# Shifting the maxima on GpSimd for one four-head exponential, with a smaller first load and new instruction orders

### What is the reference?

```python
# x: (16, 128, 128); per sequence: one subject, one domain id, one time step, (16, 128, 128) attention bias
x = rotate(x, theta, phi)                         # pairs of columns turned by two angles
x = layernorm(adapter(x, domain) + x)             # 128 -> 32 -> gelu -> 32 (chosen expert) -> 128
e = silu(sin_emb(timestep)) @ W_ada               # scale and shift of the next norm
h = layernorm(x) * (1 + scale) + shift
q, k, v = h @ Wq, h @ Wk, h @ Wv                  # 16 heads of 8 columns
p = softmax(q @ k.T / sqrt(8) + bias + mask)      # (16 heads, 128, 128)
x = h + (p @ v) @ Wo + bo
x = layernorm(x) * g2 + beta2
x = x + gelu2(x @ W1 + b1) @ W2 + b2              # 128 -> 512 -> 128
h = layernorm(x); h = norm_over_tokens(h) * softplus(gamma) + beta      # gamma, beta from the subject
gates = top2(softmax(h @ router_w))               # 8 experts
out = x + sum_e gates[e] * (relu(h @ w1[e] + b1[e]) @ w2[e] + b2[e])
```

### Which lines change?

GpSimd gets a function `shifted`: it subtracts the row minima from the four heads of a step, for the steps 1, 2, 3, 5, 6 and 7. In these steps ScalarE takes one exponential over 128x512 elements (`exps_whole`) in place of four with a bias (`exps`). The tables `before` and `exp_b1` (96 columns) move from the first load, of 144 columns, to the last part of the matrices. The loads of `x` and of the first matrices trade queues. The zeros that `filler` and the experts' bank opening read are a broadcast constant, and the tile `idle`, its memset and its semaphore go. There are 27 filler products in place of 34. The call orders of all four compute engines are new. The new orders of VectorE and of the expert units on TensorE are left out below, with the semaphore lists and the host's packing.

```diff
-    ("hyp_b1", 1), ("hyp_b2", 1), ("sty_b1", 1), ("sty_g", 1), ("sty_b", 1), ("bv", 1), ("head4", HG),
-    ("before", E * E), ("exp_b1", E * FC))
+    ("hyp_b1", 1), ("hyp_b2", 1), ("sty_b1", 1), ("sty_g", 1), ("sty_b", 1), ("bv", 1), ("head4", HG))
 MAT, NMAT = table(
     ("adapt_w", 128), ("rep_a", A), ("down_w", A), ("down_swap", A), ("ident", 128), ("turned", 128),
     ("W_ada", 2 * D), ("gamma_rows", D), ("beta_rows", D), ("Wq", D), ("Wk", D), ("Wv", D),
-    ("Wo", D), ("sty_w1", SH // 2), ("hyp_w2", SH), ("W1", FF), ("W2", FF), ("router_w", E))
+    ("Wo", D), ("sty_w1", SH // 2), ("hyp_w2", SH), ("W1", FF), ("W2", FF), ("router_w", E),
+    ("before", E * E), ("exp_b1", E * FC))
 ADA_AT, QKV_AT, STY_AT, LATE = MAT["W_ada"][0], MAT["Wq"][0], MAT["Wo"][0], MAT["W1"][0]
...
-        idle = sb("idle", [128, 512], BF16)
+        zero = nc.const_aps.tensor(0.0, (128, 1), F32).bitcast(BF16)[:, 0:1]
...
+        SHIFTED = (1, 2, 3, 5, 6, 7)
...
             sp.dma_start(vec_sb[:, :], vecs).then_inc(s_vec, 16)
-            sp.dma_start(x_sb[:, :], xT).then_inc(s_x, 16)
+            sp.dma_start(mat_sb[:, 0:ADA_AT], mats[:, 0:ADA_AT]).then_inc(s_early, 16)
             sp.dma_start(mat_sb[:, ADA_AT:QKV_AT], mats[:, ADA_AT:QKV_AT]).then_inc(s_ada, 16)
...
+            def shifted(s):
+                b, g = divmod(s, GROUPS)
+                heads = slice(g * HG, (g + 1) * HG)
+                pool.wait_ge(s_max, s * 2 + 2)
+                pool.tensor_tensor(negs[:, b, heads, :], negs[:, b, heads, :], negmax[:, b, heads].unsqueeze(2).to_broadcast([128, HG, S]),
+                                   ALU.subtract).then_inc(s_shift, 1)
...
             constants()
+            identity()
             inverse_root(0, 0)
             masked()
             inverse_root(1, 0)
-            identity()
+            inverse_root(0, 1)
             biases()
-            inverse_root(0, 1)
+            inverse_root(1, 1)
             weights2_low(0)
+            shifted(1)
+            shifted(2)
+            shifted(3)
             weights1_low(0)
-            inverse_root(1, 1)
             weights2_low(1)
             weights1_low(1)
             weights1_low(2)
             weights2_low(2)
             weights1_low(3)
+            inverse_root(2, 0)
+            shifted(5)
+            shifted(6)
+            shifted(7)
+            weights1_low(4)
+            inverse_root(3, 0)
             style_scales()
-            inverse_root(2, 0)
+            weights1_low(5)
+            inverse_root(4, 0)
             weights2_low(3)
             weights2_low(4)
-            weights1_low(4)
+            inverse_root(2, 1)
             weights2_low(5)
-            weights1_low(5)
-            inverse_root(3, 0)
             weights2_low(6)
+            hidden_low(0)
+            weights2_low(7)
             weights1_low(6)
-            inverse_root(4, 0)
-            weights2_low(7)
             weights1_low(7)
-            inverse_root(2, 1)
-            hidden_low(0)
+            inverse_root(3, 1)
             hidden_low(2)
-            inverse_root(3, 1)
             hidden_low(4)
             inverse_root(4, 1)
             hidden_low(6)
...
-                act.dma_start(mat_sb[:, 0:ADA_AT], mats[:, 0:ADA_AT]).then_inc(s_early, 16)
+                act.dma_start(x_sb[:, :], xT).then_inc(s_x, 16)
                 act.dma_start(sml_sb[:, 0:SML_LATE], smls[:, 0:SML_LATE]).then_inc(s_sml, 16)
...
+            def exps_whole(s):
+                b, g = divmod(s, GROUPS)
+                heads = slice(g * HG, (g + 1) * HG)
+                act.wait_ge(s_shift, up_to(s, SHIFTED))
+                act.activation(probs[:, b, heads, :].rearrange("p h s -> p (h s)"), negs[:, b, heads, :].rearrange("p h s -> p (h s)"),
+                               ACT.Exp, scale=-1.0).then_inc(s_exp, 2)
...
                 e, slot = n % E, n % SLOTS
+                if n == 0:
+                    act.wait_ge(s_late, 16)
                 act.wait_ge(s_eu, n + 1)
                 if n >= SLOTS:
                     act.wait_ge(s_ed, n - SLOTS + 1)
                 for c in range(FC):
                     col = slice(c * S, (c + 1) * S)
-                    ins = act.activation(hide[:, slot, col], up_bank(n)[:, col], ACT.Relu, bias=vec("exp_b1", e * FC + c, 1))
+                    ins = act.activation(hide[:, slot, col], up_bank(n)[:, col], ACT.Relu, bias=mat("exp_b1", e * FC + c, 1))
...
             time_sines()
             time_silu()
-            tables("natural_log_exp_and_others")
+            subject_out()
             queries(0, 0)
-            subject_out()
             queries(0, 1)
             queries(0, 2)
-            queries(0, 3)
+            tables("natural_log_exp_and_others")
             values(0)
             style_first_out()
+            queries(0, 3)
             exps(0)
             style_second_out()
-            exps(1)
+            exps_whole(1)
             turned_high(0)
             style_third_out()
-            exps(2)
+            exps_whole(2)
             turned_high(1)
             style_values()
-            exps(3)
+            exps_whole(3)
             turned_high(2)
             queries(1, 0)
             turned_high(3)
+            queries(1, 1)
             style_exp()
-            queries(1, 1)
+            exps(4)
+            context_turned(0)
             style_log()
             queries(1, 2)
-            values(1)
+            queries(1, 3)
             tables("exp_and_others")
-            queries(1, 3)
-            context_turned(0)
-            exps(4)
-            exps(5)
             turned_high(4)
             ff_in(0)
-            exps(6)
+            exps_whole(5)
+            values(1)
             gate(0, 0)
+            exps_whole(6)
             gate(0, 1)
             turned_high(5)
-            exps(7)
+            exps_whole(7)
             turned_high(6)
             turned_high(7)
             context_turned(1)
...
-                    pe.matmul(region, idle[:, 0:128], idle[:, 0:region.shape[-1]], start=True, stop=True)
+                    pe.matmul(region, zero.to_broadcast([128, 128]), zero.to_broadcast([128, region.shape[-1]]), start=True, stop=True)
...
-                pe.matmul(bank[:, :], idle[:, 0:128], idle[:, :], start=True, stop=False)
+                pe.matmul(bank[:, :], zero.to_broadcast([128, 128]), zero.to_broadcast([128, 512]), start=True, stop=False)
...
-            pe.wait_ge(p_idle, 1)
-            filler(P[3][:, :], 11)
+            filler(P[3][:, :], 10)
             adapter_chosen()
             adapter_bias()
-            filler(P[3][:, :], 1)
             adapter_down(0)
             adapter_up()
             adapter_turn(0)
-            filler(P[3][:, :], 1)
             adapter_out(0)
             adapter_down(1)
-            filler(P[3][:, :], 11)
+            adapter_turn(1)
+            filler(P[3][:, :], 1)
+            adapter_out(1)
+            filler(P[3][:, :], 7)
             embedding_products()
-            adapter_turn(1)
+            subject()
+            filler(P[3][:, :], 1)
             turn_normed(0)
             masks(0)
-            adapter_out(1)
-            subject()
+            masks(1)
             filler(P[3][:, :], 1)
             project_k(0)
             project_q(0)
-            masks(1)
             masks(2)
             project_v(0)
             scores(0)
+            scores(1)
             style_first()
-            scores(1)
-            style_second()
             scores(2)
             masks(3)
+            style_second()
+            scores(3)
             transposes(0)
+            masks(4)
+            turn_normed(1)
             style_third()
             transposes(1)
-            scores(3)
+            project_k(1)
             style_products()
-            turn_normed(1)
-            masks(4)
             transposes(2)
             context(0)
-            project_k(1)
+            project_v(1)
+            masks(5)
             project_q(1)
-            project_v(1)
+            transposes(3)
             context(1)
-            masks(5)
-            transposes(3)
-            masks(6)
             scores(4)
             context(2)
             context(3)
             scores(5)
             turn_context(0)
-            masks(7)
+            masks(6)
             attended_start(0)
             attended(0)
             scores(6)
             transposes(4)
+            masks(7)
+            ff_bias(0)
+            turn_ff(0)
             scores(7)
-            turn_ff(0)
-            ff_bias(0)
-            transposes(5)
             ff_up(0, 0)
             ff_up(0, 1)
+            transposes(5)
+            ff_down(0, 0)
             transposes(6)
+            ff_down(0, 1)
             pe.wait_ge(s_max, STEPS * 2)
-            filler(P[0][:, :], 2)
-            ff_down(0, 0)
-            ff_down(0, 1)
             filler(P[0][:, :], 1)
             transposes(7)
+            ff_bias(1)
             context(4)
```

(99 more changed lines are left out.)

### Where does the old version spend its time?

One profiled execution on the slowest core, in us unless ns is written; L12 is line 12 of the kernel. 1 busy time (PEld: TensorE's weight loads), 2 busy tenths in 40 slices (PEclk: granted clock), 3 DMA queues, 4 the chain that ended last, 5 costly groups with the idle time before them and its releaser, 6 DMA issues.

```text
span 69.6 us, 2081 instructions; the slowest of 8 cores (68.4 to 69.6 us)
## 1 busy us (share of the span) xinstructions
PE 64.2 (92%) x700; PEld 49.9 (72%) x700; DVE 49.7 (71%) x223; ACT 46.1 (66%) x142; POOL 38.5 (55%) x60
## 2 busy tenths in 40 slices
PE   3998999899999899699999999999999999999960
PEld 1334963775568855547896599889799999899950
DVE  5249588893999698559789978466689949508840
ACT  0606238837999979999991227899359899369100
POOL 6200007988999973069979997016835185613200
DMA  0889999999999999800000000000000000100001
GB/s 0 190 173 227 260 307 311 306 348 306 349 314 307 316 339 360 323 12 0 9 0 5 0 0 0 0 9 0 0 14 0 0 0 0 47 0 0 0 0 38
DMA packets 3081, 8.47 MB, mean 122 GB/s; under 512 B 480, under 2 KB 1456, under 8 KB 2816
## 3 DMA queue, kind: packets, MB, share of 16 engines
q1 hardware_dynamic: 2832, 8.02, 37.2%
q10 hardware_dynamic: 240, 0.34, 2.1%
HBM read 8.23 MB, written 0.13 MB: 120 GB/s over the span
## 4 chain that ended last, share of the span: by engine, by line
PE 62%; DVE 13%; ACT 11%; DMA 5%; issue 5%; ACTq 0%; DVEq 0%
PE bank L725 5%; PE bank L895 5%; DMA vec_sb<-in_vecs 5%; PE bank L897 5%; PE bank L896 5%; PE bank L865 5%; PE bank L864 5%; PE bank L866 5%; ACT probs L493 3%; DVE negs L1243 3%; PE bank L612 3%; PE bank L629 2%; DVE pT_low L1252 2%; ACT L422 2%; PE bank L891 2%
## 5 line engine op out<-in xcount | busy, mean ns | idle before, releaser
L533 ACT ACTIVATE hide<-bank,vec_sb 128x128 f32<-128x128 f32 x64 | 17.3, 398 | 5.1 <-PE bank L866 3.7
L372 POOL TENSOR_TENSOR hide_low<-hide 128x512 bf16<-128x512 f32 x8 | 9.3, 1162 | 10.4 <-ACT hide L533 10.4
L612 PE MATMUL bank<-idle 128*128 128x512 bf16 x34 | 11.3, 460 | 1.2 <-DVE idle L1027 1.2
L356 POOL TENSOR_TENSOR rstd<-mv,neghalf 128x1 f32<-128x1 f32 x8 | 4.8, 600 | 12.9 <-DVE mv L1200 12.8
L895 PE MATMUL bank<-w_sb,hide 128*128 128x128 bf16 x64 | 11.7, 219 | 0.0
L897 PE MATMUL bank<-w_sb,hide_low 128*128 128x128 bf16 x64 | 11.7, 219 | 0.0
L896 PE MATMUL bank<-w_low,hide 128*128 128x128 bf16 x64 | 11.6, 217 | 0.0
L865 PE MATMUL bank<-hT,w_low 128*128 128x128 bf16 x60 | 10.7, 218 | 0.0
L864 PE MATMUL bank<-hT,w_sb 128*128 128x128 bf16 x60 | 10.7, 218 | 0.0
L866 PE MATMUL bank<-hT_low,w_sb 128*128 128x128 bf16 x60 | 10.7, 217 | 0.0
L493 ACT ACTIVATE probs<-negs,negmax 128x128 f32<-128x128 f32 x32 | 10.1, 394 | 0.3 <-DVE negmax L1243 0.3
(11 more groups left out here) (207 smaller groups left out, 159.1 us busy)
## 6 DMA issues: line engine op xcount, KB each, us to landing
w_sb<-in_experts SPq DMA_DIRECT2D x8, 512.0 KB, 17.1
bias_sb<-in_bias SPq DMA_DIRECT2D x2, 1024.0 KB, 11.2
mat_sb<-in_mats SPq DMA_DIRECT2D x1, 516.0 KB, 16.2
mat_sb<-in_mats SPq DMA_DIRECT2D x1, 256.0 KB, 5.4
mat_sb<-in_mats ACTq DMA_DIRECT2D x1, 240.0 KB, 3.9
sml_sb<-in_smls SPq DMA_DIRECT2D x1, 203.1 KB, 6.5
mat_sb<-in_mats SPq DMA_DIRECT2D x1, 192.0 KB, 6.0
mat_sb<-in_mats SPq DMA_DIRECT2D x1, 160.0 KB, 6.3
```

The source lines that it names most:

```text
L372: pool.tensor_tensor(hide_low[:, slot, :], hide[:, slot, :], high(hide[:, slot, :]), ALU.subtract).then_inc(s_hl_pool, 1)
L533: ins = act.activation(hide[:, slot, col], up_bank(n)[:, col], ACT.Relu, bias=vec("exp_b1", e * FC + c, 1))
L612: pe.matmul(region, idle[:, 0:128], idle[:, 0:region.shape[-1]], start=True, stop=True)
```

### What were the times without the change?

| | before |
|---|---|
| device time, median of 3 runs | 71.31 us (71.2 to 71.47) |
| the profiled execution's own time | 71.38 us |
| span of the slowest core in it | 69.6 us (cores 68.4 to 69.6) |
| TensorE busy | 64.2 us (92%), 700 products |
| VectorE busy | 49.7 us (71%) |
| ScalarE busy | 46.1 us (66%) |
| GpSimd busy | 38.5 us (55%) |
| chain that ended last: TensorE, VectorE, ScalarE, DMA, issue | 62%, 13%, 11%, 5%, 5% |
| granted TensorE clock | 1.0 on all cores |

### Did it help?

Slower: a run takes 4.5% more time than it did.

The changed kernel takes 75.12 us (median of four runs, 74.32 to 76.46), against 71.32 us before. It is slower, where 69.5 us was forecast. The ratio is 1.045, with a 95% interval of 1.039 to 1.052; this ratio, and each one in the table of experiments, compares only the fast executions of a kernel (here 74.32 and 74.78 us) with the fast ones of the kernel before timed beside them, and leaves out slow ones (one half of the chip's cores at a lower clock and over 1% longer, or a time over 1.5% above the shortest of the kernel), while the medians take all executions.

A forecast was written before the change was run, and what follows sets the result against it. TensorE was taken to bind from 38.4 us on; before that, waits for VectorE and ScalarE alternate with TensorE's own list. Gains of 0.9 + 0.9 = 1.8 us took 71.31 to 69.5 us, range 68.3 to 70.9 us.

The forecast's parts named there:

- The step that failed: At the opening: the filler ahead of the adapter, 11 at 0.44 us, only covers the first load; earlier start off the path.
- the smaller first load: Before the attention: the smaller first load should start VectorE's chain about 0.3 us earlier.
- The front's gain of 0.9 us: Before the attention: 0.3 us from VectorE's earlier start, 0.6 us from the second adapter product ahead of the embedding, four fillers fewer.
- The attention's gain of 0.9 us: From 25.0 to 38.4 us: steps follow faster, capped by TensorE's 0.65 us idle and two fillers less at 0.23 us each.
- ScalarE's saving: In six attention steps: one activation of 0.59 us replaces four exponentials of 1.27 us, freeing about 4 us of ScalarE.
- the free time that I counted for GpSimd: 4.4 us free between 25.0 and 38.4 us, towards 6.2 us of subtractions; the rest from preparing some expert weights later.
- The feared loss: In the experts: subtractions delay GpSimd's low halves, units 4 to 7 wait some 2 us, about 71.9 us; slower: 0.08.

### Why was the prediction wrong?

**The main cause.** The change let TensorE's opening work end too early and its first real work come later, and TensorE then ran at half its clock for several microseconds. At the start TensorE has nothing but products of zeros, the fillers, which both fill the wait for the first loads and bring its clock up. Its first real work is the adapter, whose products need the expert that VectorE picks. Before, eleven zeros began at 1.18 us and ended at 5.3 to 6.05 us, and the adapter followed at 5.4 to 6.3 us. After, ten began at 0.76 us and ended at 4.5 to 5.2 us, and the adapter began at 6.1 to 7.2 us. Averaged over the cores the adapter starts 0.7 us later (6.48 against 5.75 us), and the way from there to the first score, the product that opens the attention, takes 1.65 us more (10.78 against 9.13 us). On the slowest core it is 0.9 and 3.1 us, which make its 4.0 us of span. Cutting the eleven zeros of the old kernel to nine, and nothing else, took 73.89 us against 71.41 us; giving the changed kernel 18 zeros in place of ten, with its loads still exchanged, took 72.61 us against 75.12 us.

**The step that failed.** I said that the opening fillers only cover the first load, so that their earlier start is off the path. They are off the path as work and on it as clock: with two of eleven taken away TensorE had 0.9 us less to do and the kernel took 2.5 us more. The old trace had the sign: eleven fillers at 0.44 us each in the opening, eleven at 0.23 us later, so the clock rose only about when they ended. On four of the eight cores before, each of the first ten still took 0.43 us. I used both numbers and drew only a duration from them.

**The exchange of the loads** had no term in my sum. I counted only the smaller first load, for 0.3 us of VectorE's chain. With the loads on their old queues that is about what it gave: the pick began 0.2 to 0.3 us sooner on average. But the first matrices went from first on ScalarE's queue, 3.9 us from issue to landing, to second on SyncE's, 5.4 us and issued 0.4 us later. The pick needs both loads and follows the later one. Exchanging the loads alone in the old kernel took 73.79 us against 71.20 us; undoing it alone in the changed kernel took 73.26 us in place of 75.12.

**Both together carry the loss on the cores.** With the loads back and 13 opening zeros, the changed kernel's slowest core took 69.4 us, against 69.6 us before, and the device time was 72.00 us. So the new orders, the constant zeros and GpSimd's subtractions carry none of the loss on the cores once the opening is covered. The new order also drops two single zeros from between the adapter's products; whether that makes a short opening worse, no run separates. The remaining 0.7% is time outside the cores' spans: 2.4 to 2.9 us in nine of ten runs, where the old kernel has 1.7 to 1.8 us. The changed kernel as it stands has the same addition in three of four runs (median 2.55 us), so some 0.7 us of its 3.8 us loss is of this kind, and its origin stays open.

**The front's gain of 0.9 us** did not exist. I counted 0.3 us for the earlier pick and 0.6 us for moving the second adapter product ahead of the time embedding, with four fillers fewer there. With the loads back and 13 opening zeros the first score comes at 14.9 us on average, as before. The 0.3 us is lost because the zeros that hold the clock end at 5.05 to 6.47 us, on most cores after the pick. The 0.6 us is not there because the embedding hangs on the chain from the adapter's pick through VectorE's and ScalarE's angle steps: before, TensorE already waited 0.30 us for ScalarE there, behind its eleven fillers. Four fillers fewer shorten no chain.

**The attention's gain of 0.9 us** came to 0.1 us: first score to end took 53.9 us against 54.0. ScalarE's saving was sized well (0.63 us for one four-head exponential, 1.28 us for four), and so was the subtraction (1.04 us). But the subtraction of the second of the eight attention steps, step 1, stood behind other work in GpSimd's list: its minima were there at 22.75 us and GpSimd began at 24.06 us. TensorE waited 1.1 us for its probabilities, on all eight cores. With step 1 done the old way, with four exponentials and no subtraction, the same stretch took 53.3 us. So about 0.7 us of the 0.9 us was there, and the free time that I counted for GpSimd was in the later stretch, not where step 1 needed it.

**The feared loss** from late low halves of the expert weights did not come: the longest wait of TensorE in the expert stage was 0.5 us, and it was for a norm of VectorE's.

**The clock at the start.** That the low clock is the normal state and work lifts it is what the Trainium skill says ("the default state is throttled, and activity releases the throttle", TensorE: Matmul & The Clock Gate, section on the HAM clock gate). The traces agree: the opening zeros begin at 0.43 us each and end at 0.22 us on the cores where the stretch was long enough. The same section of the Trainium skill says that the number of slow products differs from run to run. Here it differs from core to core: of 18 opening zeros six took 0.43 us on one core and twelve on another.

### What carries over to other kernels?

Read zeros given to TensorE by what follows them: they should last until real work is ready, on the latest core, and long enough for the product time to have dropped. Leave some spare: with 13 zeros and the loads early one core span of 80 went over 70 us, with nine 15 of 32. Before changing them or a load, check the gap between the last filler and the first real product on every core, not only on the slowest. Where one operation needs two loads, speeding up one while moving the other back by a place is a loss; and before GpSimd is given a step of a chain, look at what stands ahead of it in its list at that moment.

### What did the runs show of the hardware?

- Two products of zeros fewer, 0.9 us less of opening work, cost 2.5 us. On three of the eight cores the clock had then not risen when the zeros ended: eight small adapter products took 1.94 us in place of 1.08, and the full rate came only within the next run of fillers, near 14 us.
- A clock that has risen can fall again soon. In the changed kernel six cores started the adapter at the full rate after an idle gap of 1.1 to 1.8 us and fell to half of it, a granted 0.50, between 7 and 9.5 us, although TensorE was busy again by then.
- The clock is each core's own matter, and the time follows the worst of eight. With nine opening fillers three cores needed 12.0 to 12.3 us from the adapter to the first score, two 10.0 us and three 9.1 us. An idle gap is not always punished: one of the last three had waited 1.04 us, and two of the first three had not waited at all. What decides it on a given core no run here shows.
- A granted clock of 1.00 in the windows is no proof of the full rate: where the clock had not yet risen since the start, the column read 1.00 while each filler took 0.43 us.
- Products of a constant read with a repeated address raise the clock as those of a memory tile do: with 18 of them, all cores were at the full rate by the adapter (its eight products took 1.00 to 1.08 us).
